# Fewer fills ahead of the first projections, the first batch rotated by feature with swapped weights, and new orders on every engine

### What is the reference?

```python
def reference(x, ...):                      # x: (32, 256, 128)
    x = layernorm(x + linear_attention(x))  # phi = elu + 1, causal, hidden size 64
    x = layernorm(x + block(x))
    return x

def block(x):                               # 16 heads of size 8
    q_in = rope(x)                          # pairs (2i, 2i+1) turned by an angle of the position
    q, k, v = q_in @ Wq.T + bq, q_in @ Wk.T + bk, x @ Wv.T + bv
    ctx = softmax(causal(q @ k.T / sqrt(8))) @ v
    x1 = layernorm(x + ctx @ Wo.T + bo) * ln1_w + ln1_b
    # softmax gates over 8 experts, the top two kept; all experts are computed
    return layernorm(x1 + sum(gate_e * (x1 @ We.T + be))) * ln2_w + ln2_b
```

### Which lines change?

Ahead of the first projections stand 8 fills and the ones of pair 0, instead of 7 fills, the ones of both pairs and 6 more fills. Batch 0 is no longer rotated by token: its normalized rows are turned by TensorE first, VectorE multiplies the turned rows by a table of cosines and by one of sines, and queries and keys are each the sum of two matmuls, the second with weights whose neighbouring columns are swapped. For this the parameters carry four more tables and a bias (1026 columns, 513 KB), in a load of their own ahead of the load with the tables of the other batches. The other batches keep their rotation, on GpSimd. The lists of TensorE, ScalarE, VectorE, GpSimd and the transfers are in a new order.

```diff
-WARM = 7
+WARM = 8
+    ("cos_t", T), ("sin_t", T), ("w_qk0", 2 * D), ("w_qk0_turned", 2 * D), ("b_qk0", 2),
...
+        def query_part(b):
+            return MB[:, 0:T] if b == 0 else MA[:, 0:T]
...
             def inputs(b):                       # TensorE
+                if b == 0:
+                    for t in range(NT):
+                        last = nc.tensor.transpose(MA[:, t * P:(t + 1) * P], xh[b][:, t, :], ident)
+                        if t == 0:
+                            last._wait_ge(xh_ready.sem, xh_ready.at(b))
+                    last.then_inc(q1_ready.sem, 1)
+                    return
...
+            def first_queries_keys():
+                pe.wait_ge(u_ready.sem, u_ready.at(1))
+                for n, dst in enumerate((query_part(0), key_part(0))):
+                    for i, name in enumerate(("w_qk0", "w_qk0_turned")):
+                        done = mm(dst, cut[name][:, n * D:(n + 1) * D], rot_first[:, i, :], start=i == 0, stop=i == 1)
+                        if n == 0:
+                            done._wait_ge(rot_first_ready.sem, rot_first_ready.at(0, i + 1))
+                    done.then_inc(qk_ready.sem, 1)
...
             ones(0)
+            lin_projections(0)
             ones(1)
-            fill(6)
-            lin_projections(0)
-            fill(2)
+            fill(1)
             lin_keys(0)
...
             lin_projections(1)
             fill(3)
+            inputs(0)
+            fill(2)
+            first_queries_keys()
+            values(0)
             lin_keys(1)
-            fill(3)
-            inputs(0)
-            fill(3)
-            queries_keys(0)
             lin_scores(1)
-            values(0)
-            value_bias_turned()
+            inputs(1)
             lin_denominators(1)
             lin_output(1, 0)
-            inputs(1)
+            queries_keys(1)
             lin_output(1, 1)
+            value_bias_turned()
             value_bias_out()
-            queries_keys(1)
             a_unit(0, 0, 0)
...
+            def rotary_by_feature():             # VectorE, in place of rotary(0)
+                dve.wait_ge(loaded[2].sem, loaded[2].at(0))
+                for i, name in enumerate(("cos_t", "sin_t")):
+                    done = vec.tensor_tensor(rot_first[:, i, :], MA[:, 0:T], cut[name], ALU.mult)
+                    if i == 0:
+                        done._wait_ge(q1_ready.sem, q1_ready.at(0))
+                    done.then_inc(rot_first_ready.sem, 1)
...
             lin_residual(0)                      # VectorE's list
             statistics0(0)
+            moments0(0)
             lin_residual(1)
-            moments0(0)
+            norm0(0)
             statistics0(1)
+            rotary_by_feature()
             moments0(1)
+            query_map(1)
             key_map(1)
-            norm0(0)
-            rotary(0)
...
+        "cos_t": np.tile(cos, (1, H)).T, "sin_t": -np.tile(sin, (1, H)).T,
+        "w_qk0_turned": np.concatenate([head_last(wi[0:D])[:, other].T, head_last(wi[D:2 * D])[:, other].T], axis=1),
```

More of the change, by code:

```diff
@@ L263, in expert_bank_user @@
             return b - 1, ep + 2
-        loaded = [signal(f"loaded{i}", 1, 16) for i in range(5)]
+        loaded = [signal(f"loaded{i}", 1, 16) for i in range(6)]
         xt_landed = signal("xt_landed", 1, 16)
@@ L469, in _ @@
             maxima_rows(0, 1)
+            shift_rows(2)
+            expert_bias()
             query_rows(2)
@@ L597, in inputs @@
                     if t == 0:
-                        first._wait_ge(rot_ready.sem, rot_ready.at(b))
+                        first._wait_ge(rot_ready.sem, rot_ready.at(b - 1))
                 for t in range(NT):
@@ L610, in values @@
             def values(b):
+                if b == 0:
+                    pe.wait_ge(loaded[3].sem, loaded[3].at(0))
+                    pe.wait_ge(rot_first_ready.sem, rot_first_ready.at(0))
+                ready = (xqT_ready.sem, xqT_ready.at(0)) if b == 0 else (lo_ready.sem, lo_ready.at(b))
                 for t in range(NT):
@@ L831, in _ @@
             b_unit(0, 0, 0)
+            b_unit(0, 0, 1)
             maxima_turned(0, 1)
-            b_unit(0, 0, 1)
             a_unit(1, 0, 2)
             a_unit(1, 1, 0)
-            b_unit(0, 0, 2)
-            b_unit(0, 1, 0)
             a_unit(1, 1, 1)
             inputs(2)
+            b_unit(0, 0, 2)
+            a_unit(1, 1, 2)
+            b_unit(0, 1, 0)
+            queries_keys(2)
             b_unit(0, 1, 1)
             b_unit(0, 1, 2)
+            a_unit(1, 2, 0)
             weighted(0, 0)
+            a_unit(1, 2, 1)
@@ L843, in _ @@
+            a_unit(1, 2, 2)
+            values(2)
             b_unit(0, 2, 0)
             b_unit(0, 2, 1)
-            queries_keys(2)
+            weighted(0, 1)
             b_unit(0, 2, 2)
             b_unit(0, 3, 0)
-            weighted(0, 1)
+            maxima_turned(1, 0)
+            a_unit(1, 3, 0)
+            a_unit(1, 3, 1)
             b_unit(0, 3, 1)
-            a_unit(1, 1, 2)
-            a_unit(1, 2, 0)
             b_unit(0, 3, 2)
-            values(2)
-            a_unit(1, 2, 1)
@@ L855, in _ @@
             weighted(0, 2)
+            a_unit(1, 3, 2)
+            a_unit(2, 0, 0)
             weighted(0, 3)
-            maxima_turned(1, 0)
-            a_unit(1, 2, 2)
+            maxima_turned(1, 1)
+            a_unit(2, 0, 1)
+            a_unit(2, 0, 2)
             by_token(0, 0)
             by_token(0, 1)
-            a_unit(1, 3, 0)
+            b_unit(1, 0, 0)
+            b_unit(1, 0, 1)
+            inputs(3)
+            a_unit(2, 1, 0)
+            b_unit(1, 0, 2)
             context_turned(0)
-            a_unit(1, 3, 1)
+            a_unit(2, 1, 1)
@@ L878, in _ @@
+            a_unit(2, 2, 0)
             b_unit(1, 2, 1)
-            queries_keys(3)
+            a_unit(2, 2, 1)
             b_unit(1, 2, 2)
+            b_unit(1, 3, 0)
             weighted(1, 1)
-            b_unit(1, 3, 0)
             b_unit(1, 3, 1)
-            a_unit(2, 0, 2)
             x1_turned(0)
+            maxima_turned(2, 0)
+            a_unit(2, 2, 2)
             b_unit(1, 3, 2)
[L887 to L890, removed]
+            a_unit(2, 3, 0)
@@ L891, in _ @@
+            a_unit(2, 3, 1)
+            a_unit(2, 3, 2)
+            a_unit(3, 0, 0)
             weighted(1, 2)
             weighted(1, 3)
[L893 to L905, removed]
+            a_unit(3, 0, 1)
@@ L906, in _ @@
+            logits(0)
+            maxima_turned(2, 1)
             b_unit(2, 0, 0)
@@ L908, in _ @@
             experts(0, 0)
-            a_unit(3, 0, 1)
             b_unit(2, 0, 2)
             b_unit(2, 1, 0)
-            maxima_turned(2, 1)
-            experts(0, 1)
-            a_unit(3, 0, 2)
+            by_token(1, 0)
+            by_token(1, 1)
             b_unit(2, 1, 1)
             b_unit(2, 1, 2)
-            x1_turned(1)
-            experts(0, 2)
-            weighted(2, 0)
[L920 to L924, removed]
+            a_unit(3, 0, 2)
+            context_turned(1)
+            b_unit(2, 2, 0)
+            a_unit(3, 1, 0)
+            output(1)
+            b_unit(2, 2, 1)
+            weighted(2, 0)
+            experts(0, 1)
+            b_unit(2, 2, 2)
             weighted(2, 1)
-            b_unit(2, 2, 2)
             b_unit(2, 3, 0)
@@ L929, in _ @@
             a_unit(3, 1, 2)
+            experts(0, 2)
+            a_unit(3, 2, 0)
+            a_unit(3, 2, 1)
+            maxima_turned(3, 0)
             b_unit(2, 3, 1)
             b_unit(2, 3, 2)
-            a_unit(3, 2, 0)
-            maxima_turned(3, 0)
+            a_unit(3, 2, 2)
+            x1_turned(1)
+            experts(0, 3)
+            a_unit(3, 3, 0)
+            logits(1)
             weighted(2, 2)
-            a_unit(3, 2, 1)
             weighted(2, 3)
-            a_unit(3, 2, 2)
-            a_unit(3, 3, 0)
-            by_token(2, 0)
             b_unit(3, 0, 0)
             a_unit(3, 3, 1)
+            b_unit(3, 0, 1)
             a_unit(3, 3, 2)
-            b_unit(3, 0, 1)
+            by_token(2, 0)
             by_token(2, 1)
             b_unit(3, 0, 2)
-            b_unit(3, 1, 0)
             experts(1, 0)
             context_turned(2)
-            experts(1, 1)
+            b_unit(3, 1, 0)
+            b_unit(3, 1, 1)
             maxima_turned(3, 1)
             output(2)
-            b_unit(3, 1, 1)
+            b_unit(3, 1, 2)
+            experts(1, 1)
             experts(1, 2)
-            b_unit(3, 1, 2)
-            experts(1, 3)
             weighted(3, 0)
@@ L958, in _ @@
             b_unit(3, 2, 1)
+            experts(1, 3)
+            b_unit(3, 2, 2)
+            x1_turned(2)
+            b_unit(3, 3, 0)
             weighted(3, 1)
[L960 to L963, removed]
+            logits(2)
             b_unit(3, 3, 1)
+            fill_tail(2)
             b_unit(3, 3, 2)
-            logits(2)
-            fill_tail(2)
+            experts(2, 0)
```

(186 more changed lines are left out.)

146 lines of the change are left out of this document (64 added, 82 removed).

### What does the profiler show before the change?

The page is one execution under the profiler, slowest core; times in us unless marked ns, Lnnn a source line. Parts: engine busy times, 40 slices in busy tenths (PEclk is TensorE's granted clock), DMA queues, the critical chain, the costliest instruction groups (busy, mean ns, idle before and its releaser), DMA issues.

```text
span 133.5 us, 2756 instructions; the slowest of 8 cores (130.2 to 133.5 us)
## 1 busy us (share of the span) xinstructions
PE 114.6 (86%) x889; PEld 82.5 (62%) x899; DVE 93.1 (70%) x305; ACT 70.0 (52%) x178; POOL 70.3 (53%) x79
## 2 busy tenths in 40 slices
PE   5999799867999999899999899999999788978500
PEld 1334746644567776577777788767997567737500
DVE  5205796748997084981699984887984388888991
ACT  3014085146208993287923376886489837456041
POOL 7999961600243788997342057472917956135100
PEclk9999999999999999999999999999999999999995
DMA  3899200635300043000332000000000001000102
GB/s 85 207 283 319 92 10 0 142 97 135 100 3 2 7 131 103 4 5 5 82 107 57 0 2 0 7 0 2 0 2 8 0 0 39 5 2 0 39 0 79
DMA packets 5888, 7.22 MB, mean 54 GB/s; under 512 B 641, under 2 KB 4849, under 8 KB 5874
## 3 DMA queue, kind: packets, MB, share of 16 engines
q1 hardware_dynamic: 5658, 6.85, 18.9%
q10 hardware_dynamic: 216, 0.20, 0.6%
HBM read 3.26 MB, written 0.52 MB: 28 GB/s over the span
## 4 chain that ended last, share of the span: by engine, by line
PE 43%; DVE 28%; POOL 9%; issue 7%; ACT 5%; DMA 3%; SPq 2%; DVEq 0%; ACTq 0%; POOLq 0%
DVE mx L1453 11%; PE bank L784 5%; PE bank L498 5%; PE bank L683 4%; PE bank L689 4%; DMA k_st<-hl 3%; PE bank L708 3%; PE bank L782 3%; DVE x_in L1547 3%; PE bank L643 2%; DVE st L1366 2%; PE bank L605 2%; PE bank L640 2%; POOL shared L1840 2%; PE bank L723 1%
## 5 line engine op out<-in xcount | busy, mean ns | idle before, releaser
L1453 DVE TENSOR_REDUCE mx<-bank 128x2 f32<-128x512 f32 (+1 forms) x48 | 30.7, 685 | 3.1 <-PE bank L646 1.8
L1098 ACT ACTIVATE shared<-bank 128x512 f32<-128x512 f32 x48 | 27.0, 597 | 7.5 <-PE bank L683 5.5
L1840 POOL TENSOR_SCALAR_AFFINE_SELECT shared<-shared 128x1024 f32<-128x1024 f32 x16 | 17.9, 1122 | 13.1 <-ACT shared L1098 13.1
L784 PE MATMUL bank<-w_hl,x_hl 128*128 128x256 f32 x96 | 15.7, 281 | 0.0
L683 PE MATMUL bank<-q_st,k_st 128*128 128x256 f32 x64 | 14.0, 313 | 0.2 <-ACT shared L1098 0.2
L643 PE MATMUL bank<-k_st,q_st 128*128 128x512 f32 x32 | 14.0, 456 | 0.0
L784 PEld LDWEIGHTS bank<-w_hl,x_hl 128*128 128x128 f32 x96 | 13.6, 189 | 0.0
L708 PE MATMUL bank<-shared,v_aug 128*32 128x256 f32 x128 | 10.6, 391 | 1.7 <-POOL shared L1840 1.7
L640 PE MATMUL bank<-k_st,q_st 128*128 128x256 f32 x32 | 9.4, 373 | 1.8 <-DMA k_st<-hl 1.8
L782 PE MATMUL bank<-eb_st,ones_r 128*128 128x256 f32 x32 | 9.8, 306 | 1.2 <-DVE mx L1453 0.5
L1819 POOL MEMSET k_st<- 128x4096 f32 x3 | 10.5, 3513 | 0.0
(11 more groups left out here) (149 smaller groups left out, 244.3 us busy)
## 6 DMA issues: line engine op xcount, KB each, us to landing
q_st<-hl SPq DMA_DIRECT2D x12, 128.0 KB
k_st<-hl SPq DMA_DIRECT2D x21, 64.0 KB
pack<-params SPq DMA_DIRECT2D x1, 716.0 KB, 9.8
x_in<-x SPq DMA_DIRECT2D x2, 256.0 KB, 7.2
pack<-params SPq DMA_DIRECT2D x1, 512.0 KB, 11.0
out<-u_lin SPq DMA_DIRECT2D x4, 128.0 KB, 1.9
pack<-params SPq DMA_DIRECT2D x1, 449.0 KB, 7.5
pack<-params SPq DMA_DIRECT2D x1, 385.0 KB, 5.6
```

What stands on the lines that cost most here:

```text
L784: last = mm(dst, x1_hl[b % 2][:, part, t * P:(t + 1) * P], w_hl[:, w_part, cols], start=False, stop=(part, w_part) == (0, 1))
L1098: run(dst, src, ACT.Exp, scale=SCALE)._wait_ge(b_ready.sem, b_ready.at(s, slot + 1)).then_inc(b_used.sem, 1)
L1453: vec.tensor_reduce(dst, src, AX.X, ALU.max)._wait_ge(a_ready.sem, a_ready.at(b, slot + 1)).then_inc(a_used.sem, 1)
L1840: gp.affine_select(out=blocks, in_=blocks, compare_op=ALU.is_ge, fill=0.0, base=0, pattern=[[0, 2 * G], [1, P]], channel_multiplier=-1)._w ...
```

### What were the times without the change?

| what | before |
|---|---|
| time, median of 3 | 135.0 us |
| profiled execution | 135.07 us, span of its slowest core 133.5 us |
| spans of the cores | 130.2 to 133.5 us |
| TensorE busy | 114.6 us (86%) |
| VectorE busy | 93.1 us (70%) |
| ScalarE busy | 70.0 us (52%) |
| GpSimd busy | 70.3 us (53%) |
| first score matmul begins | 30.92 us |
| chain that ended last | TensorE 43%, VectorE 28%, GpSimd 9%, issue 7% |

### What was predicted before the run?

Full TensorE was taken to bound the kernel from the first score matmul on, its start set by a serial head. Terms 2.7 + 0.8 + 0.5 = 4.0 us off the head, orders zero net, gave 131.0 us, range 129.0 to 133.8 us.

### Faster or slower?

The edit saved 6.1% of the run time.

The changed kernel takes 126.93 us (median of 4 runs) beside 135.07 us for the kernel before: a ratio of 0.939 with an interval of 0.9341 to 0.9438, 8.1 us less. The profiled execution took 126.82 us, with a span of 125.3 us on its slowest core.

A forecast was written before the change was run, and what follows sets the result against it.

The forecast's parts named there:

- the new orders of all engines: Whole kernel: the reordered engine lists may give some back or add some; counted as zero net.
- The full window in the middle: Middle 20 us: TensorE busy 19.87 us at granted clock 1.00; kernel taken as TensorE-bound from the first score matmul on.
- The size of the head: Serial way up to the first score matmul: ends 4.0 us earlier, the sum of 2.7, 0.8 and 0.5 us.
- The warming: Before the first projections: six fills go, two ones matmuls move behind, one fill is added; projections start 2.7 us earlier.
- the rotation (0.8 us): Batch 0, rotation to queries and keys: about 1.6 us go, second products add about 1.1; net 0.5 to 1 us.
- batch 0's place in the order (0.5 us): Head: putting root and norm of batch 0 ahead of batch 1's work gives an estimated 0.5 us.
- the second products of queries and keys: Batch 0's projection: query and key each take two products, adding about 1.1 us before the keys are out.
- its strongest risk: Fewer fills keep TensorE at its lower level in the head, new orders leave it waiting for maxima: 136 us; slower 0.08.
- the gain of the head reaches the end: From the head to the kernel's end: most of the head's earlier end was assumed to reach the end.
- The extra 513 KB of tables: Loads in the head: the extra half megabyte lands before the stack transfers and should not delay them.

### Why the prediction missed

**What set the result.** The kernel went from 135.07 to 126.93 us. Along its slowest core, 4.9 us came from a head that ends earlier (first score matmul at 26.04 instead of 30.92 us), and 3.7 us from a shorter way from there to the fills behind batch 3's output projection (81.0 instead of 84.7 us), less 0.4 us in the tail. Most of the shorter way is the work of the new orders of the engines: with the new head and the old orders behind it the kernel took 129.48 us, by the ratios 2.2 us more than the changed kernel, and that way took 83.8 to 84.1 us on every core, against 80.7 to 81.0 us; with the old head and the new orders it took 131.83 us instead of 135.71 us, and that way 81.0 us.

**The failed step: the new orders of all engines were counted as zero net.** They were worth 3.0 us of that way with the head held equal; the other 0.7 us of it came with the new head, under the old orders (84.7 against 83.8 to 84.1 us). Its cause was not isolated: the order of the transfers and the place of the copy of the expert weights differ between these two as well. The orders alone carry the predicted 131.0 us down to about 128 us, or to 128.8 us by the 2.2 us of the whole time, in both cases out of the range of 129.0 to 133.8 us; the 0.9 us that the head came out too small would have left 130.1 us, inside it. The profile of before had room for it: TensorE, although busy in 19.87 of 20 us from 80 us on, was busy in only 18.61 of 20 us between 50 and 70 us and 18.70 of 20 between 90 and 110 us. The full window in the middle was taken to stand for the whole, and it did not.

**The size of the head, predicted 4.0, measured 4.9 us.** The warming was sized right. The first projections began at 5.64 instead of 8.32 us, the 2.7 us of the sum, and with the warming alone changed the kernel took 132.9 us beside 135.71 us (2.8 us by the medians, 2.5 by the ratio). The mis-sized terms are the rotation (0.8 us) and batch 0's place in the order (0.5 us), 1.3 us together against 4.88 - 2.68 = 2.2 us. Batch 0 was normalized 3.5 us earlier (15.33 instead of 18.85 us), 0.8 us more than the warming gave, by the order of VectorE and ScalarE (no run changed that order alone); from there to the first score matmul it took 10.7 instead of 12.1 us, 1.4 us less. The rotation gives 1.1 us of that: behind the normalized batch the first transfer of the queries is issued after 2.84 instead of 3.96 us, on every core, and with the old rotation in the otherwise changed kernel it was 3.96 us again. The prediction charged the second products of queries and keys in full against the transfers that spread them, but the first transfer of the queries is issued at 18.18 us, before the keys' matmuls end at 18.33 us.

**What the rotation by feature also does.** With batch 0 rotated by token in the otherwise changed kernel the time was 131.19 us, 4.1 us more. On cores that kept their clock the way from the normalized batch 0 to the first score matmul was 1.6 us longer (12.0 to 12.3 against 10.4 to 10.7 us); on the slowest one TensorE, busy in 3.4 and 3.3 of 5 us in the head, fell to a granted clock of 0.75 around 25 to 30 us, and its scores began at 29.12 us. The prediction had named such a fall as its strongest risk, for the case that fills go; the changed kernel, with ten fills fewer in its head, did not show it there: its slowest core is busy in 4.91 and 4.01 of 5 us over the same windows (15 to 25 us) and keeps 1.00. Such a fall isn't bound to fewer fills either: with the old warming, the old rotation and the new orders behind them, two cores were granted 0.73 and 0.71 between 26 and 31 us. That the fall makes up the rest of the 4.1 us is argued from these cores, not measured by a run of its own.

**That the gain of the head reaches the end held.** With the warming alone changed and with the warming alone put back, the way behind the first score matmul kept its length to 0.2 us (84.5 against 84.7 us; 81.0 against 81.0 us). The extra 513 KB of tables did not delay the transfers that spread queries and keys: they landed at 9.8 us and the last load at 17.1 us, the first of those transfers was issued at 18.18 us, and their landing is no longer TensorE's last wait before the scores.

**What is shown of the orders, and what stays open.** Halving the twelve maxima of batch 2 took 3.1 us off VectorE; with the old orders the way shrank by 0.9 us, with the new ones by nothing; the whole times (129.59 and 127.62 us) did not show it. So about 0.9 us of the 3.0 us is VectorE being full, 9.7 of 10 us between 61 and 71 us, while TensorE needs its results. The old orders also leave TensorE without work for 1.3 us up to 61 us, where the new ones leave it for 0.4 us, and for 1.5 us in the 11 us ahead of the long fill, mostly for masks of GpSimd and copies of ScalarE, where the new ones wait for 0.5 us in their last 8 us; but the new ones have a wait of their own of 1.4 us that ends at 89 us. Which single move brings how much was not measured. Of the 3.0 us, 1.8 us is TensorE's busy time, of which one fill is 0.2 us. Its matmul ends are modelled, so short waits between matmuls may be counted as busy, and this part can't be split further from the trace. The Trainium skill says this of them in "Perfetto Trace Analysis", section "Tensor Engine Instruction (MATMUL, LD_WEIGHTS)": the end time on TensorE is an estimate. A shorter busy time for the same matmuls and one fill fewer, 78.5 against 80.3 us, fits that.

### What carries over to other kernels?

Sum the waits of TensorE over the whole profile before calling a stage full: one window of 20 us with 99% busy said nothing about the stretches before and after it, and reordering them was worth about as much as the warming (2.2 to 3.0 us and 2.5 to 2.8 us). When two changes may be entangled, splice head and tail crosswise and measure the length of one fixed stretch on all cores; here it agreed to 0.3 us over the eight cores while whole times moved by more. Fills ahead of the first real work cost most on the core that is still at the lower level (six took 2.74 instead of 1.47 us); here they could end when the first operands had landed.

### What was unexpected of the hardware?

- With equal code, cores differ in when TensorE rises to its higher level. Before, six fills behind the ones took 1.47 us on one core and 2.74 us on another, and the projections began at 6.6 to 6.7 us on six cores and at 8.3 us on two. After, with only the ones of pair 0 between the warming and the projections, these began at 5.14 to 5.65 us on all. The Trainium skill says in "TensorE: Matmul & The Clock Gate", section "Part 1: The HAM clock gate", that the activity window runs freely and does not restart with the kernel, so that the rise moves from run to run. Here the rise did move, between cores and between executions; what moves it no run here shows.
- The granted clock of the profile reads 1.00 for the windows from 0 to 10 us on every core of the kernel after, although its first eight fills take 3.57 us, 0.45 us each, the lower level (the ten of the long fill take 2.32 us). In the head, durations tell the level, the clock column does not.
- A fall can come late and on some cores only. In the kernel with batch 0 rotated by token, core 4 was busy in 3.39 of 5 us from 85 us on and was then granted 0.67 for 5 us, at a cost of 1.6 us on the way to the long fill (82.5 instead of 80.9 us); core 6 fell likewise (3.40 of 5 us, then 0.68), while core 0 was busy in 3.42 of 5 us there and kept 1.00. The changed kernel has that gap too, 3.56 of 5 us busy on its slowest core, and kept 1.00 in the execution shown.
